# Two row-tiles of x per transfer, and one inverse root for two tiles, at the head of a graph-attention layer

## The chip, the cores and the metric

One Trainium2 chip, the program on its 8 cores. Each core works on its own 1024 tokens with all the weights and exchanges nothing with the others. The time is the device time of the slowest core in microseconds (us).

## The reference

The input is 128 graphs of 64 nodes with 512 channels; each core holds 16 graphs. Everything is float32. The layer is

```python
nx = layernorm(x, ln1_g, ln1_b)
q, k, v = nx @ Wq + bq, nx @ Wk + bk, nx @ Wv + bv      # 8 heads of 64
attn = softmax(where(adj, q k^T / 8, -1e9))
x = x + (attn @ v) @ Wo + bo
nx = layernorm(x, ln2_g, ln2_b)
return x + gelu(nx @ W1 + b1) @ W2 + b2                 # 512 -> 2048 -> 512
```

## The kernel before

The 1024 tokens of a core are 8 tiles of 128 tokens (tiles 0 to 3 are the first half, 4 to 7 the second). A matrix product in float32 quality is made of three products of split operands: each operand has a high part (`_hi`, rounded) and a low part (`_lo`, what the rounding left out), and `split3` multiplies low by high, high by low and high by high. So each weight that lands is split by ScalarE (a copy that rounds, `weight_hi`, `wq_hi_of`) and then by GpSimd or VectorE (a subtraction, `weight_lo`, `wq_lo_of`).

The program is written out by hand for each engine, one list of steps per engine, with semaphores between them. No engine takes its steps in another order than its list. At the head of the program these lists matter:

- SyncE issues nearly all transfers: the four tiles of the first half of x (L292, 256 KB each), the first quarter of Wq (L293), the rest of Wq (L294), Wk (L295), the tiles 4 to 7 of x (L297), Wv (L298), two broadcast rows (L299, L300), the mask (L301), Wo (L302) and the first W1 and W2.
- VectorE makes the first layer norm. For a tile t, `ln_stats` (L712, waits for the landing of the tile), `ln_aggr` (L716, mean and variance), `ln_eps` (L720, adds the epsilon) and `ln_norm` (L725, subtracts the mean and multiplies by the inverse root). The order is: statistics, aggregate and epsilon of tile 0, the same of tile 1, normalisation of 0 and 1, statistics of 2 and 3, aggregates, two epsilons, normalisation of 2 and 3, then `wq_lo_of(0)` (L735).
- GpSimd raises variance plus epsilon to the power -1/2 (`rstd_of`, L326), one column for each tile: four instructions for the first half, one of four columns for the second.
- TensorE transposes each normalised tile in four blocks (`token_transposes`, L1207), and starts `first_queries` (L1039, L1043) once ScalarE has scaled a transposed block of the four tiles (`affine`, L491) and the first quarter of Wq is split. Block k of all four tiles is one 128x512 operand, so ScalarE's first `affine` waits for the last tile's transpose.
- ScalarE splits the weights between its `affine` steps. In its list, `weight_hi(3)`, the split of Wo (L486), stands ahead of `affine(1, 0)`, the first block of the second half, and of everything behind it: the keys (`take_k`, L501) and the fourth query block (`take_q`, L496), which free the PSUM banks that TensorE's next products need.
- TensorE's order is the list `PE_ORDER`. After the four query blocks and the first key block of the first half it holds ("T", 1), the transposes of the second half (L1207 again, on the tile called v in the profile).

Of the kernel before, what the change touches and what calls it, by code (L numbers as in the profile page):

```python
# [14 lines left out]
P = 128  # L15
# [7 lines left out]
TILES = 4  # L23
PAIRS = TILES // 2
GT = TILES * P
NG = TOKENS // GT
NT = NG * TILES
# [53 lines left out]
def units_through(g, j):  # L81
    return UNIT_ORDER.index((g, j)) + 1
# [9 lines left out]
def adj_layer(nc, x_dram, adj, cols_dram, rows_dram, wqkvo, w1, w2, out_dram):  # L92
    x_tiles, out_tiles = (a.rearrange("(n p) d -> n p d", p=P) for a in (x_dram, out_dram))

    ctx = ExitStack()
    with ctx:
# [11 lines left out]
        def sem(name):  # L108
            return ctx.enter_context(nc.semaphore(name))
# [12 lines left out]
        x = sb("x", [P, NT, HID])  # L122
# [91 lines left out]
        def acc_bank(n, tile):  # L214
# [11 lines left out]
        x_loaded = [sem(f"x{t}_loaded") for t in range(NT)]  # L226
# [7 lines left out]
        stats_done, moments_done, var_done, rstd_done, zn_done = (  # L234
            [sem(f"ln{i}_{n}") for i in (1, 2)] for n in ("stats", "moments", "var", "rstd", "zn"))
# [35 lines left out]
        @block.sync  # L271
        def _(sp):
            def load_w1(n):

                if n == 1:
                    sp.wait_ge(u_done, units_through(1, 9))
                elif n == 2:
                    sp.wait_ge(plain_done["C22"], 1)
                elif n > 2:
                    sp.wait_ge(p_done[3], n - 2)  # L280
                sp.dma_start(w1_raw[n % 2][:, 0:4], w1[n]).then_inc(w1_loaded[n % 2], 16)

            def load_w2(n):

                if n < 2:
                    sp.wait_ge(u_done, UNITS)
                else:
                    sp.wait_ge(tile_done[NT - 1], n - 1)
                sp.dma_start(w2_raw[n % 2][:, :, :], w2[n]).then_inc(w2_loaded[n % 2], 16)

            for t in range(TILES):
                sp.dma_start(x[:, t, :], x_tiles[t]).then_inc(x_loaded[t], 16)  # L292
            sp.dma_start(w_raw[0][:, 0], wqkvo[0][:, 0]).then_inc(wq0_loaded, 16)  # L293
            sp.dma_start(w_raw[0][:, 1:KC], wqkvo[0][:, 1:KC]).then_inc(w_loaded[0], 16)  # L294
            sp.dma_start(w_raw[1][:, :, :], wqkvo[1]).then_inc(w_loaded[1], 16)  # L295
            for t in range(TILES, NT):
                sp.dma_start(x[:, t, :], x_tiles[t]).then_inc(x_loaded[t], 16)  # L297
            sp.dma_start(w_raw[2][:, :, :], wqkvo[2]).then_inc(w_loaded[2], 16)  # L298
            sp.dma_start(bv_all[:, :], rows_dram[0].partition_broadcast(P)).then_inc(bv_loaded, 16)  # L299
            sp.dma_start(bo_all[:, :], rows_dram[1].partition_broadcast(P)).then_inc(bo_loaded, 16)  # L300
            sp.dma_start(mask[:, :, :], adj).then_inc(mask_loaded, 16)  # L301
            sp.dma_start(w_raw[3][:, :, :], wqkvo[3]).then_inc(w_loaded[3], 16)  # L302
            load_w1(0)
            load_w2(0)
            load_w2(1)
            load_w1(1)

            sp.wait_ge(x_biased, NT)
            sp.dma_start(b2_all[:, :], rows_dram[2].partition_broadcast(P)).then_inc(b2_loaded, 16)
            for n in range(2, NQ):  # L310
                load_w1(n)
                load_w2(n)
            for t in LAST_TILES:
                if t < TILES:
                    sp.wait_ge(out_done, t + 1)
                else:
                    sp.wait_ge(acc_added, TILES * (NQ - 2) + t + 1)
                sp.dma_start(out_tiles[t], x[:, t, :]).then_inc(stored, 16)
            sp.wait_ge(stored, 16 * NT)

        @block.gpsimd
        def _(pool):
            def rstd_of(ln, first, last, count):

                pool.wait_ge(var_done[ln], count)
                pool.tensor_tensor(rstd[:, ln, first:last], var_eps[:, ln, first:last], minus_half[:, 0:last - first],  # L326
                                   ALU.pow).then_inc(rstd_done[ln], 1)

            def wq_lo_of(c):
                pool.wait_ge(w_hi_done[0], c + 1)  # L330
                pool.tensor_tensor(w_lo[0][:, c, :], w_raw[0][:, c], w_hi[0][:, c, :].bitcast(F32),
                                   ALU.subtract).then_inc(wq_split[c], 1)

            def weight_lo(i, chunks):
                pool.wait_ge(w_hi_done[i], 1)
                pool.tensor_tensor(w_lo[i][:, chunks, :], w_raw[i][:, chunks, :], w_hi[i][:, chunks, :].bitcast(F32),
                                   ALU.subtract).then_inc(w_split[i], 1)

            def fill_neg(n):

                if n > 0:
                    pool.wait_ge(exp_done, n)
                pool.memset(scores[:, :, :, :], NEG).then_inc(neg_filled, 1)
# [58 lines left out]
            def w2_lo_of(n):  # L402
# [6 lines left out]
            pool.wait_ge(filled, 2)  # L409
            pool.affine_select(out=ident[:, :], in_=ident[:, :], compare_op=ALU.not_equal, fill=1.0,  # L410
                               base=0, pattern=[[-1, P]], channel_multiplier=1).then_inc(ident_done, 1)
            rstd_of(0, 0, 1, 1)
            rstd_of(0, 1, 2, 2)
            rstd_of(0, 2, 3, 3)
            rstd_of(0, 3, 4, 4)
            wq_lo_of(1)
            wq_lo_of(2)
            wq_lo_of(3)
            weight_lo(1, slice(0, KC // 2))
            fill_neg(0)  # L420
            rstd_of(0, TILES, NT, TILES + 1)
            weight_lo(3, slice(0, KC))
            bias_x(0)
            bias_x(1)
# [283 lines left out]
        @block.vector  # L708
        def _(dve):
            def ln_stats(t):  # L710
                dve.wait_ge(x_loaded[t], 16)
                dve.bn_stats(stats[:, 0, t, :], x[:, t, :]).then_inc(stats_done[0], 1)  # L712

            def ln_aggr(t):
                dve.wait_ge(stats_done[0], t + 1)
                dve.bn_aggr(moments[:, 0, t, :], stats[:, 0, t, :]).then_inc(moments_done[0], 1)  # L716

            def ln_eps(first, last):
                dve.wait_ge(moments_done[0], last)
                dve.tensor_scalar(var_eps[:, 0, first:last], moments[:, 0, first:last, 1], EPS, None,  # L720
                                  ALU.add).then_inc(var_done[0], 1)

            def ln_norm(t):
                dve.wait_ge(rstd_done[0], min(t, TILES) + 1)
                dve.tensor_scalar(z1[t // TILES][:, t % TILES, :], x[:, t, :], moments[:, 0, t, 0:1], rstd[:, 0, t:t + 1],  # L725
                                  ALU.subtract, ALU.mult).then_inc(zn_done[0], 1)

# [133 lines left out]


            ln_stats(0)
            ln_aggr(0)
            ln_eps(0, 1)
            ln_stats(1)
            ln_aggr(1)
            ln_eps(1, 2)
            ln_norm(0)
            ln_norm(1)  # L870
            ln_stats(2)
            ln_stats(3)
            ln_aggr(2)
            ln_aggr(3)
            ln_eps(2, 3)
            ln_eps(3, 4)
            ln_norm(2)
            ln_norm(3)
            wq_lo_of(0)
# [408 lines left out]
```

## Time and profile before

| | us |
|---|---|
| time before, median of 2 runs (297.7 to 298.24) | 297.97 |
| the profiled execution's own time | 296.0 |
| its span on the slowest core, core 4 | 294.5 |
| spans of the 8 cores | 291.3 to 294.5 |
| TensorE busy on core 4 | 279.3 (95%) |
| VectorE, ScalarE, GpSimd busy on core 4 | 158.6, 143.0, 134.1 |

The span is the time from a core's first to its last instruction; 1.5 us of the profiled execution's own time lie around it. The busy times are sums over all stages; the granted clock of TensorE is 1.000 of its full speed as a mean on all eight cores.

### The profile page before, as it was taken

The page shows a single profiled execution, that of the slowest core. Times are in us where ns is not written, and L with a number is a line of the kernel's source. Part 1 is how long each engine was busy: PE and PEld are TensorE (multiplying, and loading weights), DVE is VectorE, ACT ScalarE, POOL GpSimd, SP SyncE. Part 2 cuts the span into 40 slices and gives each one's busy share as a digit, 9 for nine tenths or more (in the row PEclk, how much of TensorE's full clock was granted, in tenths as well). Part 3 has the DMA queues.
Part 4 walks back from the last instruction along what each step waited for, and adds up shares of the span by engine and source line. Part 5 has one row for each costly group of instructions (what it writes and reads, how often), then busy time and mean ns, then how long its engine had stood idle before and what let it go on. Part 6 is the DMA issues. An engine that isn't in the chain of part 4 may idle for free.

```text
span 294.5 us, 5059 instructions; the slowest of 8 cores (291.3 to 294.5 us)
## 1 busy us (share of the span) xinstructions
PE 279.3 (95%) x1718; PEld 228.2 (78%) x1718; DVE 158.6 (54%) x219; ACT 143.0 (49%) x217; POOL 134.1 (46%) x106
## 2 busy tenths in 40 slices
PE   0699979999999999999999999999999999999995
PEld 0588868888788878868878888888888888888884
DVE  3688398953517998476946243244153342342453
ACT  2375671355570296656855454363465254452410
POOL 2273392065151231767386833925845655453000
PEclk9999999999999999999999999999999999999999
DMA  6999100300003000000102104004004012020024
GB/s 139 281 306 239 48 0 2 142 3 2 1 0 109 3 2 2 0 1 0 37 38 85 60 0 142 0 3 142 0 2 142 2 48 96 0 73 0 1 107 178
DMA packets 6072, 17.96 MB, mean 61 GB/s; under 512 B 800, under 2 KB 928, under 8 KB 5664
## 3 DMA queue, kind: packets, MB, share of 16 engines
q1 hardware_dynamic: 5904, 17.63, 18.9%
q8 instruction: 14, 0.23, 0.3%
q14 instruction: 10, 0.08, 0.1%
q10 hardware_dynamic: 144, 0.02, 0.1%
HBM read 15.55 MB, written 2.10 MB: 60 GB/s over the span
## 4 chain that ended last, share of the span: by engine, by line
PE 84%; DMA 7%; SPq 4%; issue 2%; ACT 2%; DVE 1%; DVEq 0%; ACTq 0%
PE lin L87 8%; PE lin L89 7%; PE lin L88 7%; DMA wo_lo_raw<-in_wqkvo 7%; PE ps_r L87 5%; PE ps_out L87 5%; PE ps_out L89 5%; PE ps_r L88 5%; PE ps_r L89 5%; PE ps_out L88 5%; PE ps_x L87 5%; PE ps_x L89 4%; PE ps_x L88 4%; PE ps_z L89 2%; PE ps_z L88 2%; PE ps_z L87 2%
## 5 line engine op out<-in xcount | busy, mean ns | idle before, releaser
L842 DVE TENSOR_TENSOR x<-ps_r,x 128x512 f32<-128x512 f32 x30 | 20.7, 692 | 55.2 <-PE ps_r L89 55.2
L566 ACT ACTIVATE snaps<-ps_x 128x512 f32<-128x512 f32 x21 | 12.6, 599 | 37.9 <-PE ps_x L89 37.9
L832 DVE TENSOR_TENSOR h_lo<-h_lo_raw,h_hi 128x512 fp32r<-128x512 f32 x32 | 24.1, 758 | 11.3 <-ACT h_hi L588 11.2
L399 POOL TENSOR_TENSOR w_lo<-w_lo_raw,w_hi 128x1024 fp32r<-128x1024 f32 x7 | 16.8, 2401 | 29.0 <-ACT w_hi L537 29.0
L404 POOL TENSOR_TENSOR w_lo<-w_lo_raw,w_hi 128x1024 fp32r<-128x1024 f32 x8 | 19.2, 2397 | 15.7 <-ACT w_hi L541 15.7
L581 ACT ACTIVATE h_lo_raw<-h_lo_raw,cols 128x512 f32<-128x512 f32 x21 | 15.2, 724 | 22.5 <-DVE h_lo_raw L827 22.5
L87 PE MATMUL ps_out<-w_hi,h_lo 128*128 128x512 f32 x64 | 25.0, 391 | 0.3 <-DVE h_lo L832 0.3
L89 PE MATMUL ps_out<-w_hi,h_hi 128*128 128x512 f32 x64 | 24.9, 389 | 0.0
L88 PE MATMUL ps_out<-w_lo,h_hi 128*128 128x512 f32 x64 | 24.9, 389 | 0.0
L326 POOL TENSOR_TENSOR rstd<-var_eps,minus_half 128x1 f32<-128x1 f32 (+1 forms) x13 | 8.7, 670 | 34.6 <-DVE var_eps L801 26.1
L87 PE MATMUL ps_r<-w_hi,h_lo 128*128 128x512 f32 x60 | 23.5, 392 | 0.0
L88 PE MATMUL ps_r<-w_lo,h_hi 128*128 128x512 f32 x60 | 23.4, 389 | 0.0
L89 PE MATMUL ps_r<-w_hi,h_hi 128*128 128x512 f32 x60 | 23.3, 389 | 0.0
L588 ACT ACTIVATE h_hi<-h_lo_raw 128x512 fp32r<-128x512 f32 x32 | 20.1, 632 | 4.0
L394 POOL TENSOR_TENSOR w_lo<-w_lo_raw,w_hi 128x768 fp32r<-128x768 f32 (+1 forms) x8 | 15.3, 1911 | 7.5 <-ACT w_hi L533 6.5
L87 PE MATMUL ps_x<-t_hi,w_lo 128*128 128x512 f32 x42 | 16.3, 389 | 0.0
L88 PE MATMUL ps_x<-t_lo,w_hi 128*128 128x512 f32 x42 | 16.3, 389 | 0.0
L89 PE MATMUL ps_x<-t_hi,w_hi 128*128 128x512 f32 x42 | 16.3, 389 | 0.0
L518 ACT ACTIVATE probT<-ps_probT 64x512 f32<-64x512 f32 x16 | 9.5, 592 | 12.9 <-PE ps_probT L1074 12.6
L827 DVE TENSOR_TENSOR h_lo_raw<-ps_z,snaps 128x512 f32<-128x512 f32 x14 | 9.6, 689 | 11.3 <-ACT snaps L566 10.6
L749 DVE TENSOR_TENSOR nx_lo<-nx_lo_raw,nx_hi 128x512 fp32r<-128x512 f32 x8 | 11.7, 1507 | 4.9 <-ACT nx_lo_raw L491 4.7
L87 PE MATMUL lin<-nx_hi,wk_lo 128*128 128x512 f32 x32 | 12.9, 403 | 1.6 <-ACT qT L496 1.6
(171 smaller groups left out, 752.1 us busy)
## 6 DMA issues: line engine op xcount, KB each, us to landing
w_lo_raw<-in_w SPq DMA_DIRECT2D x16, 512.0 KB, 4.4
x<-in_x SPq DMA_DIRECT2D x8, 256.0 KB, 8.1
out<-x SPq DMA_DIRECT2D x8, 256.0 KB, 2.1
wk_lo_raw<-in_wqkvo SPq DMA_DIRECT2D x1, 1024.0 KB, 13.3
wv_lo_raw<-in_wqkvo SPq DMA_DIRECT2D x1, 1024.0 KB, 12.3
wo_lo_raw<-in_wqkvo SPq DMA_DIRECT2D x1, 1024.0 KB, 19.2
wq_lo_raw<-in_wqkvo SPq DMA_DIRECT2D x1, 768.0 KB, 10.7
wq_lo_raw<-in_wqkvo SPq DMA_DIRECT2D x1, 256.0 KB, 9.0
```

The costliest lines, as they stand in the source:

```text
L87: pe.matmul(out, lhs[1], rhs[0], start=first, stop=False, skip_group_check=resumed)
L88: pe.matmul(out, lhs[0], rhs[1], start=False, stop=False, skip_group_check=resumed)
L89: return pe.matmul(out, lhs[0], rhs[0], start=False, stop=last, skip_group_check=resumed)
L394: pool.tensor_tensor(w1_lo[n % 2][:, part], w1_raw[n % 2][:, part], w1_hi[n % 2][:, part].bitcast(F32), ALU.subtract).then_inc(w1a_split, 1)
L399: pool.tensor_tensor(w1_lo[n % 2][:, 4:8], w1_raw[n % 2][:, 4:8], w1_hi[n % 2][:, 4:8].bitcast(F32), ALU.subtract).then_inc(w1s_split, 1)
L404: pool.tensor_tensor(w2_lo[n % 2][:, :, :], w2_raw[n % 2][:, :, :], w2_hi[n % 2][:, :, :].bitcast(F32), ALU.subtract).then_inc(w2_split, 1)
L566: act.activation(snaps[:, j], ps_x[:, :], ACT.Copy).then_inc(snap_done[j], 1)
L581: act.activation(raw, source, ACT.Gelu, bias=b1_cols[:, m:m + 1]).then_inc(gelu_done[c], 1)
L588: act.activation(hi, raw, ACT.Copy).then_inc(h_hi_done[c], 1)
L749: dve.tensor_tensor(nxT_lo[g][:, k], nxT_raw[g][:, k], nxT_hi[g][:, k].bitcast(F32), ALU.subtract).then_inc(nx_split, 1)
L832: dve.tensor_tensor(lo, raw, hi.bitcast(F32), ALU.subtract).then_inc(h_split[c], 1)
L842: dve.tensor_tensor(x[:, tile], acc_bank(n, tile), x[:, tile], ALU.add).then_inc(acc_added, 1)
```

## The change

The four loads of the first half of x become two, of two tiles each. The semaphore of a load now covers two tiles, so the statistics of tile 0 and of tile 1 both wait for the same landing, and those of tiles 2 and 3 for the second. One `ln_eps` and one `rstd_of` serve two tiles. VectorE's order becomes: statistics of 0 and 1, aggregates, one epsilon, normalisation of 0, statistics and aggregates of 2 and 3, one epsilon, normalisation of 1, 2 and 3. GpSimd has two instructions of two columns where it had four of one. The counts that later waits use are lowered to match.

```diff
-            for t in range(TILES):
-                sp.dma_start(x[:, t, :], x_tiles[t]).then_inc(x_loaded[t], 16)
+            for i in range(PAIRS):
+                sp.dma_start(x[:, 2 * i:2 * i + 2, :],
+                             x_dram[2 * i * P:2 * (i + 1) * P].rearrange("(n p) d -> p n d", p=P)).then_inc(x_loaded[i], 16)
...
-            rstd_of(0, 0, 1, 1)
-            rstd_of(0, 1, 2, 2)
-            rstd_of(0, 2, 3, 3)
-            rstd_of(0, 3, 4, 4)
+            rstd_of(0, 0, 2, 1)
+            rstd_of(0, 2, 4, 2)
...
-            rstd_of(0, TILES, NT, TILES + 1)
+            rstd_of(0, TILES, NT, PAIRS + 1)
...
-                dve.wait_ge(x_loaded[t], 16)
+                dve.wait_ge(x_loaded[t // 2 if t < TILES else t], 16)
...
-                dve.wait_ge(rstd_done[0], min(t, TILES) + 1)
+                dve.wait_ge(rstd_done[0], min(t // 2, PAIRS) + 1)
...
             ln_stats(0)
+            ln_stats(1)
             ln_aggr(0)
-            ln_eps(0, 1)
-            ln_stats(1)
             ln_aggr(1)
-            ln_eps(1, 2)
+            ln_eps(0, 2)
             ln_norm(0)
-            ln_norm(1)
             ln_stats(2)
             ln_stats(3)
             ln_aggr(2)
             ln_aggr(3)
-            ln_eps(2, 3)
-            ln_eps(3, 4)
+            ln_eps(2, 4)
+            ln_norm(1)
             ln_norm(2)
             ln_norm(3)
             wq_lo_of(0)
```

## Rows read from the trace of the kernel before

**Rows 1.** Spans and mean granted TensorE clock, cores 3, 4 and 5.

```profile
core 3: 291.3 us, clock 1.000
core 4: 294.5 us, clock 1.000
core 5: 293.1 us, clock 1.000
```

**Rows 2.** Core 4's chain that ended last (start, us, what), early part.

```profile
12.54 19.21 DMA wo_lo_raw<-in_wqkvo
```

**Rows 3.** Timeline of ScalarE, split of Wo (start, us, what): core 4, then core 5.

```profile
31.84 1.92 ACT L486 ACTIVATE wo_hi<-wo_lo_raw 128x2048 fp32r<-128x2048 f32 x1 [3.13 <-DMA wo_lo_raw<-in_wqkvo]
...
29.09 1.91 ACT L486 ACTIVATE wo_hi<-wo_lo_raw 128x2048 fp32r<-128x2048 f32 x1
```

**Rows 4.** Timeline of TensorE: second-half transposes on cores 3, 4, 5; core 4's later wait.

```profile
28.11 0.38 PE L1207 MATMUL ps_scores<-ident,v 128*128 128x128 f32 x2
...
29.47 0.38 PE L1207 MATMUL ps_scores<-ident,v 128*128 128x128 f32 x2
...
29.95 0.38 PE L1207 MATMUL ps_scores<-ident,v 128*128 128x128 f32 x2
...
38.39 0.47 PE L87 MATMUL lin<-nx_hi,wk_lo 128*128 128x512 f32 x1 [1.55 <-ACT qT L496]
```

**Rows 5.** Timeline of VectorE at the head, core 4.

```profile
4.41 0.69 DVE L712 BATCH_NORM_STATS2 stats<-x 128x6 f32<-128x512 f32 x1 [4.41 <-DMA x<-in_x]
...
6.79 0.55 DVE L725 TENSOR_SCALAR qT<-x,moments,rstd 128x512 f32<-128x512 f32 x1
7.85 0.55 DVE L725 TENSOR_SCALAR qT<-x,moments,rstd 128x512 f32<-128x512 f32 x1 [0.51 <-POOL rstd L326]
8.31 1.28 DVE L712 BATCH_NORM_STATS2 stats<-x 128x6 f32<-128x512 f32 x2
9.80 0.34 DVE L720 TENSOR_SCALAR var_eps<-moments 128x1 f32<-128x1 f32 x2
10.75 1.24 DVE L725 TENSOR_SCALAR qT<-x,moments,rstd 128x512 f32<-128x512 f32 x2 [0.61 <-POOL rstd L326]
```

**Rows 6.** GpSimd's inverse roots: timeline on core 4; L326's group (min/median/max ns).

```profile
6.98 0.76 POOL L326 TENSOR_TENSOR rstd<-var_eps,minus_half 128x1 f32<-128x1 f32 x1 [0.64 <-DVE var_eps L720]
10.10 1.24 POOL L326 TENSOR_TENSOR rstd<-var_eps,minus_half 128x1 f32<-128x1 f32 x2 [2.35 <-DVE var_eps L720]
...
L326 POOL TENSOR_TENSOR rstd<-var_eps,minus_half x13: 540/548/1017, 5.8 to 129.7; 128x1 f32<-128x1 f32 x12, 128x4 f32<-128x4 f32 x1
```

**Rows 7.** SyncE's issues of x, first half, core 4.

```profile
1.06 1.81 SPq L292 DMA_DIRECT2D x<-in_x  x4
```

**Rows 8.** Issue to landing, L292: core 4 tiles 0-1, 1-2, 3; core 5 tiles 0-1.

```profile
DMA to landing us min/median/max: 3.3/3.3/3.4
...
DMA to landing us min/median/max: 3.4/4.5/5.7
...
DMA to landing us min/median/max: 6.0/6.0/6.0
...
DMA to landing us min/median/max: 3.7/3.8/4.0
```

**Rows 9.** Timeline of ScalarE and TensorE up to the first product, core 4.

```profile
12.04 0.63 ACT L482 ACTIVATE wq_hi<-wq_lo_raw 128x512 fp32r<-128x512 f32 x1 [8.99 <-DMA wq_lo_raw<-in_wqkvo]
12.85 1.45 ACT L491 ACTIVATE nx_hi<-ps_scores,cols 128x512 fp32r<-128x512 f32 x2 [0.18 <-PE ps_scores L1207]
13.77 0.77 PE L1039 MATMUL lin<-nx_hi,wq_lo 128*128 128x512 f32 x1 [0.38 <-ACT nx_hi L491]
```

**Rows 10.** First matmul at the shorter duration, timeline of TensorE: core 3, then 5.

```profile
15.63 0.39 PE L1039 MATMUL lin<-nx_hi,wq_hi 128*128 128x512 f32 x1
...
19.06 0.39 PE L1039 MATMUL lin<-nx_hi,wq_lo 128*128 128x512 f32 x1
```

**Rows 11.** Busy time by stretch, core 4: PE, PEld, DVE, ACT, POOL, PEclk, DMA share, GB/s.

```profile
5.00:6.00 1.00, 0.00 (x0) 0.00 (x0) 0.79 (x4) 0.00 (x0) 0.20 (x1) 1.00 0.28 33
```

## The prediction

> **What bounds the kernel now.** I began with the spans of the cores [rows 1], because the metric is the slowest core and this change touches only the first 15 us of each. Core 4 ends at 294.5, core 5 at 293.1, core 3 at 291.3, and all show a full mean clock. TensorE is busy for 95% of core 4's span, so a microsecond counts where TensorE waits, and nowhere else. Next, the chain that ended last on core 4 [rows 2]: its long early piece is no step of the layer norm but the transfer of Wo, issued at 12.54 and landed 19.21 later, at 31.75. ScalarE stands idle for 3.13 before it can split Wo [rows 3], everything behind that split is late, and TensorE waits 1.55 for a query block at 38.39 [rows 4]. On core 5 the split of Wo starts at 29.09 with no wait; Wo was there in time.
>
> So there are two kinds of cores, and the transposes of the second half mark them [rows 4]. TensorE reaches them at 28.11 on core 3 and at 29.95 on core 5. Span minus that time is 263.2 and 263.15: behind this point these cores run alike, and what delays TensorE's head delays their end one for one. On core 4 it is 29.47, and 29.47 + 263.15 = 292.6; the 1.55 of waiting for what hangs on Wo brings it to 294.2, near its 294.5. The slowest core is therefore set by the landing of Wo at 31.75 and has slack on the side of the head: 294.5 - 263.15 = 31.35 is the latest time at which TensorE may reach those transposes before the head, not Wo, sets the end. That is 1.9 later than core 4 does now, and 1.4 later than core 5.
>
> What sets the head itself: the normalisations of the first half on VectorE [rows 5], TensorE's transposes, ScalarE's first scaled block at 12.85, the first product at 13.77 [rows 9]. The first quarter of Wq is there earlier on core 4: its rounding runs from 12.04 to 12.67, and ScalarE then still waits 0.18 for the transposes.
>
> **The change, step by step, on core 4.** (1) The landing. Tile 0 is issued at 1.06 and the four issues take 1.81 [rows 7], so they start about 0.47 apart: 1.06, 1.53, 2.0, 2.45. Tile 0 lands 3.3 after its issue, at 4.36, and its statistics start at 4.41. Tile 1 lands 3.4 after its issue, at 4.93; tile 3 at 2.45 + 6.0 = 8.45 [rows 8]. I let the pair of 512 KB land when its second tile landed, so the statistics start at about 5.0, which is 0.6 later. The bounds: 4.4 (no later than tile 0, if one transfer costs no more than one did), and 7.7, when tile 2 landed (2.0 + 5.7 [rows 8]), if a transfer of this size reaches into the slow stretch behind tile 1. I take 5.0, since the bytes are the same and in the same order. On core 5 tile 1 lands at 1.53 + 4.0 = 5.5 where tile 0 landed at 1.06 + 3.7 = 4.8: 0.7 later.
>
> (2) To the first normalisation. From the start of a pair of statistics to an epsilon there are 9.80 - 8.31 = 1.49 [rows 5]; there the epsilon waits for the first aggregate only, and now it needs the second, so between 0 and 0.2 comes on top; I take 1.65. From the epsilon to GpSimd's start are 10.10 - 9.80 = 0.30. The inverse root of two columns isn't in the trace: one column takes 0.55 and four take 1.02 [rows 6], so those are its bounds, and a straight line between them gives 0.71. From the root's end (6.98 + 0.76 = 7.74) to the normalisation at 7.85 are 0.11. Sum: 1.65 + 0.30 + 0.71 + 0.11 = 2.77, so tile 0 is normalised from 7.8, where it was 6.79. By itself that is hidden: TensorE only transposes the tile, and waits for the others anyway.
>
> (3) The second pair. Behind a normalisation the next statistics start after 8.31 - 7.85 = 0.46, at 8.25. But they now wait for tile 3 too, landed at 8.45, so 8.5. This is the added wait; behind it on VectorE stands the whole rest of the half, and GpSimd's second root and TensorE wait for that. Then 1.65 + 0.30 to the root, beside which the normalisation of tile 1 runs. A root beside a normalisation took 0.76 where 0.55 is the median [rows 5, 6], so I add 0.21 to 0.71. Then 0.11. Tile 2 is normalised from 8.5 + 1.65 + 0.30 + 0.92 + 0.11 = 11.5, where it was 10.75: 0.75 later. Two separate roots (1.24 [rows 6]) have become one of 0.92, so tile 3 follows 0.46 behind and ends at 12.5, where it ended at 10.75 + 1.24 = 11.99.
>
> The row of the root that ran beside a normalisation shows a loss of 0.21, with its end 0.40 behind the normalisation's. The Trainium skill, "SBUF — State Buffer", section "Who interferes with whom", says that GpSimd and a VectorE instruction in a two-port mode exclude each other for the whole instruction, and that a VectorE instruction with at most one SBUF input outside these modes doesn't contend. By full exclusion the old root would have ended 0.11 + 0.55 behind the normalisation (6.79 + 0.55 = 7.34), at 8.0, and it ended at 7.74; by no contention it would have ended at 7.53. The row lies between. The sum would be 0.1 to 0.2 more or 0.2 less by the one or the other.
>
> (4) To the first product. The transposes of tiles 2 and 3 follow one another without a gap, so the start of tile 2 counts: all of it moves by 0.75, the scaled block to 13.6 and the first product to 14.5 [rows 9]. What VectorE owes beside that, the low part of Wq's first quarter, starts when ScalarE's rounding ends at 12.67, and tile 3 ends at 12.5: not late. Its cover was 0.7 wide and is 0.2 now. For core 5 the same sum is its 0.7 for the landing, no wait for tile 3 (about 8.0 there), 0.09 less on the chain from the first statistics to tile 2 (before 10.75 - 4.41 = 6.34; now 2.77 + 0.46 + 1.65 + 0.30 + 0.92 + 0.11 = 6.21): 0.6 later. The bounds on either core: 0.0 if the pair lands like tile 0, 1.0 with a root of 1.02 twice and both epsilons at their later end. An earlier time isn't excluded: 0.1.
>
> (5) What is moved on the queues. SyncE issues two fewer instructions of 0.47, so everything behind is issued up to 0.9 earlier. I cost that at nothing for Wo: it waits 19.21 from its issue to its landing behind some 5 MB in the same queue [rows 2], so its landing follows from bytes, not from its issue. GpSimd loses two roots; the two that stay stand before its first low part of Wq, which waits for ScalarE (later than 14). The counts of the second half's root shift with it; no wait is added there.
>
> **The sum.** TensorE's head is 0.75 later on core 4 and 0.6 on core 5. Core 5 goes to 293.1 + 0.6 = 293.7. Core 4 would reach the second half's transposes at 30.2, still before 31.35, and its end stays with Wo at 294.5; its wait of 1.55 shrinks to about 0.8. The slowest span: 294.5 + 0. With the 1.5 around it that is 296.0, as in the profiled execution; the median of the timed runs is 1.97 above it, so 297.97 + 0 = 298.0.
>
> **The rivals.** *A. The pair lands in the slow stretch (slower).* Between 5 and 6 us the transfer engines are 0.28 busy and move 33 GB/s [rows 11], and tiles 2 and 3 need 5.7 and 6.0 instead of 3.3. If the pair's last pieces fall behind that gap, the first statistics start at 7.7 and the head is 3.3 later on all cores. Core 5 then ends at 293.1 + 3.3 = 296.4, that is 1.9 above 294.5: 299.9. It decides from 1.4 of delay on core 5. Against it: all of tile 1 landed by 4.93, and the pair holds no more bytes.
>
> *B. Wo lands earlier (faster).* If the earlier issues and the larger transfers close the gap of 1 us at 5 to 6 us, all that is queued lands up to 1.0 earlier; core 4 then ends at 293.5 and core 5 at 293.7 becomes the slowest: 0.8 less, 297.2. For it: the gap is real. Against it: x, Wq and Wk had all been issued by then, so late issues did not cause it. The Trainium skill says in "DMA: Bandwidth & Descriptors", section "Rules for kernel authors", that small transfers are to be coalesced into large ones; its fit in "Anatomy of one DMA — SWDGE (gpsimd) path", 2.0 us plus bytes at 436 GB/s, gives an estimate of 3.2 for the pair, which would land at 4.3 on core 4 and make the head no later. The trace's two tiles land 0.57 apart although each takes 3.3 to 3.4, so the fixed part is already overlapped.
>
> *C. Wo lands later, or the clock comes up later.* Wo's landing differs by 2.7 or more between cores (before 29.09 on core 5, 31.75 on core 4), and a new order of requests may move the worst one by 0.7: 298.7. TensorE's matmuls of 512 columns shorten from 0.63 to 0.39, the step from its 1.2 GHz to its 2.4 GHz level, at 15.63 on core 3 and at 19.06 on core 5 [rows 10], so the head differs by over a microsecond from this alone. A core that has both the later head and the latest step ends near core 5's 293.7 plus up to 0.5, still not above 294.5.
>
> *D. The change doesn't do what it says.* If the pair's root and epsilon save what the common landing costs, the head is unmoved; the time is again 298.0.
>
> **Chances.** Hidden on the slowest core (the forecast, with D): 0.62, between 297.5 and 298.5. B 0.13, near 297.2. C 0.17, 298.5 to 299.3. A 0.08, near 299.9. Taking in B and most of C gives 296.9 to 299.3. About 2% (6 us) is what a measurement of this kernel tells from no change; no case reaches it, so within 2% has 0.97, faster 0.01, slower 0.02.
>
> **What the profile of the changed kernel would show.** First statistics near 5.0 on core 4 (step 1 fails above 5.8); one epsilon and one root of about 0.7 per pair (2); the second pair's statistics idle until the landing on the cores where tile 3 is late (3); the first product 0.4 to 1.0 later than 13.77 (4); Wo's split again at 31 to 32 on the slowest core, with a shorter wait of TensorE behind it (5). Cores like 3 and 5 should end 263.15 after their second-half transposes. The prediction is wrong if the slowest core has no wait for Wo, or if Wo's worst landing moves by more than 1 us.

## The result, and the profile after

The changed kernel is 1.0026 times the kernel before, interval [1.0014, 1.0037]: medians of 297.86 and 297.24 over interleaved runs on one chip, 0.26% or some 0.8 us slower. It is no change by the 2% bound, but it is above nothing. In some runs of these kernels, most often in e11 (8 of 11) and e2 (5 of 14), two or more cores showed a lower granted clock, mostly near 0.90, and the time was 15 us or more longer; the ratios and intervals leave these runs out.

The profiled execution took 299.06. Its spans and granted clocks, core by core, against [rows 1]:

```profile
core 0: 294.8 us, clock 1.000
core 1: 293.7 us, clock 0.998
core 2: 293.9 us, clock 1.000
core 3: 294.2 us, clock 1.000
core 4: 297.3 us, clock 0.993
core 5: 295.8 us, clock 1.000
core 6: 293.7 us, clock 1.000
core 7: 293.1 us, clock 1.000
```

Two cores stand out, and for two reasons. Core 5 is late from the first transfer on; core 4 loses its time behind Wo. Only core 4 has a mean clock visibly below 1. Its end is not typical of the changed kernel: 299.06 is the longest of the 35 executions that were counted, and the only one of them whose slowest core has a mean clock below 0.997. In the other 34 the slowest core keeps its clock.

**The landing.** The time from issue to landing of the two transfers of x, core 4 and then core 5, against [rows 8]:

```profile
DMA to landing us min/median/max: 4.7/5.5/6.3
...
DMA to landing us min/median/max: 7.2/8.3/9.4
```

The first is issued at 1.06, so it lands at 5.8 on core 4 and at 8.3 on core 5. VectorE's timeline on core 4, against [rows 5]:

```profile
5.84 1.29 DVE L711 BATCH_NORM_STATS2 stats<-x 128x6 f32<-128x512 f32 x2 [5.84 <-DMA x<-in_x]
...
7.53 0.17 DVE L719 TENSOR_SCALAR var_eps<-moments 128x2 f32<-128x2 f32 x1
...
8.66 0.55 DVE L724 TENSOR_SCALAR qT<-x,moments,rstd 128x512 f32<-128x512 f32 x1 [0.97 <-POOL rstd L327]
9.13 1.28 DVE L711 BATCH_NORM_STATS2 stats<-x 128x6 f32<-128x512 f32 x2
...
12.12 1.00 DVE L724 TENSOR_SCALAR qT<-x,moments,rstd 128x512 f32<-128x512 f32 x2 [0.67 <-POOL rstd L327]
```

the same engine's first statistics on core 5:

```profile
8.37 1.29 DVE L711 BATCH_NORM_STATS2 stats<-x 128x6 f32<-128x512 f32 x2 [8.37 <-DMA x<-in_x]
```

GpSimd's two roots on core 4, against [rows 6]:

```profile
7.85 0.71 POOL L327 TENSOR_TENSOR rstd<-var_eps,minus_half 128x2 f32<-128x2 f32 x1 [6.05 <-DVE var_eps L719]
11.11 0.90 POOL L327 TENSOR_TENSOR rstd<-var_eps,minus_half 128x2 f32<-128x2 f32 x1 [2.55 <-DVE var_eps L719]
```

and the first product on core 4, against [rows 9]:

```profile
15.13 0.77 PE L1036 MATMUL lin<-nx_hi,wq_lo 128*128 128x512 f32 x1 [0.38 <-ACT nx_hi L490]
```

Read the starts as a chain. From the first statistics to the first product there are 15.13 - 5.84 = 9.29. Read in the same two rows of each of the eight cores, this distance is 9.27 to 9.29 on all of them, where core 4 had 13.77 - 4.41 = 9.36 before. So everything from the landing to the first product is as quick as before, a trifle quicker, and the landing alone sets how late the first product is. The first statistics on cores 0 to 7 were at 4.73, 4.66, 4.86, 4.05, 4.41, 4.86, 4.18 and 4.66; they are at 7.59, 5.67, 5.43, 6.82, 5.84, 8.37, 6.46 and 5.95.

**The end.** TensorE's timeline at the transposes of the second half, core 4 and core 5, against [rows 4]:

```profile
29.58 0.38 PE L1204 MATMUL ps_scores<-ident,v 128*128 128x128 f32 x2
...
32.33 0.38 PE L1204 MATMUL ps_scores<-ident,v 128*128 128x128 f32 x2
```

Not all of the lateness arrives here. On core 4 the first product is 1.36 later and these transposes only 0.11; on core 5 it is 3.42 (14.22 to 17.64) and 2.38. Between the two points the matmuls of 512 columns shorten from 0.63 to 0.39. The first row with the shorter duration on core 4, before and after:

```profile
18.58 0.39 PE L1039 MATMUL lin<-nx_hi,wq_lo 128*128 128x512 f32 x1
...
16.84 0.40 PE L1036 MATMUL lin<-nx_hi,wq_lo 128*128 128x512 f32 x1
```

Over all profiles this step comes 0.3 to 5.2 behind the first product, with single tiles and with pairs alike, so nothing shows that the change moves it. Here it came earlier behind a later product, and took back most of core 4's delay.

From the transposes on, core 5 ends 295.8 - 32.33 = 263.5 later: late transposes, late end, one for one, though the 263.15 has become 263.5 on cores that wait for nothing. Core 4 is there at 29.58 and would end at 293.1 by that. What it has instead is a late Wo. ScalarE's split of it and then TensorE's products on core 4, against [rows 3, 4]:

```profile
32.78 1.92 ACT L485 ACTIVATE wo_hi<-wo_lo_raw 128x2048 fp32r<-128x2048 f32 x1 [3.96 <-DMA wo_lo_raw<-in_wqkvo]
...
36.57 0.39 PE L89 MATMUL lin<-nx_hi,wk_hi 128*128 128x512 f32 x1
39.34 0.47 PE L87 MATMUL lin<-nx_hi,wk_lo 128*128 128x512 f32 x1 [2.38 <-ACT qT L495]
...
40.34 0.42 PE L88 MATMUL lin<-nx_lo,wk_hi 128*128 128x512 f32 x1
40.57 0.62 PE L89 MATMUL lin<-nx_hi,wk_hi 128*128 128x512 f32 x1
...
43.55 0.59 PE L87 MATMUL lin<-wv_hi,nx_lo 128*128 128x512 f32 x1
43.98 0.40 PE L88 MATMUL lin<-wv_lo,nx_hi 128*128 128x512 f32 x1
```

and the busy time by stretch there (columns as in [rows 11]; the third number from the right is the granted clock):

```profile
40.00:42.00 2.00, 2.00 (x8) 1.57 (x7) 2.00 (x2) 2.00 (x4) 2.00 (x2) 0.64 0.00 0
42.00:44.00 2.00, 2.00 (x7) 1.51 (x6) 2.00 (x2) 0.51 (x2) 2.00 (x2) 0.51 0.00 0
```

The wait is 2.38 where it was 1.55. Then comes what the profiled execution of the kernel before did not have: from 40.57 to 43.98 the clock is at its 1.2 GHz level and the matmuls take 0.63 instead of 0.39. Their starts are 0.43 apart instead of 0.23, over eight of them: 8 x 0.2 = 1.6 us. 293.1 + 2.4 + 1.6 = 297.1, near the 297.3.

SyncE's issues of x and of Wo on core 4, against [rows 7] and the 12.54 of [rows 2]:

```profile
1.06 0.95 SPq L292 DMA_DIRECT2D x<-in_x  x2
...
11.70 1.26 SPq L303 DMA_DIRECT2D wo_lo_raw<-in_wqkvo  x1
```

Wo is issued 0.84 earlier, and lands 0.9 later.

### The profile page after: what moved, and what is told of

Read it like the earlier page. It is cut to its first block, busy times and chain, and to the rows that moved or that the text cites. A ratio compares the mean times of both kernels' runs of the same rounds, so it can differ in the third digit from the quotient of the medians.

```text
span 297.3 us, 5049 instructions; the slowest of 8 cores (293.1 to 297.3 us)
## 1 busy us (share of the span) xinstructions
PE 279.6 (94%) x1718; PEld 228.4 (77%) x1718; DVE 159.1 (54%) x217; ACT 143.1 (48%) x217; POOL 134.0 (45%) x104
## 4 chain that ended last, share of the span: by engine, by line
PE 87%; DVE 5%; ACT 2%; issue 2%; DMA 2%; POOL 0%; DVEq 0%; ACTq 0%; POOLq 0%
PE lin L87 8%; PE lin L89 7%; PE lin L88 7%; PE ps_r L87 5%; PE ps_out L87 5%; PE ps_r L88 5%; PE ps_out L88 5%; PE ps_r L89 5%; PE ps_out L89 5%; PE ps_x L87 5%; PE ps_x L88 4%; PE ps_x L89 4%; PE lin L1036 3%; PE ps_z L88 2%; PE ps_z L89 2%; PE ps_z L87 2%
## 5 line engine op out<-in xcount | busy, mean ns | idle before, releaser
L327 POOL TENSOR_TENSOR rstd<-var_eps,minus_half 128x1 f32<-128x1 f32 (+2 forms) x11 | 8.0, 725 | 36.1 <-DVE var_eps L800 26.0
L748 DVE TENSOR_TENSOR nx_lo<-nx_lo_raw,nx_hi 128x512 fp32r<-128x512 f32 x8 | 12.8, 1643 | 4.5 <-ACT nx_lo_raw L490 4.3
```

Of the source, the lines that this page charges most:

```text
L748: dve.tensor_tensor(nxT_lo[g][:, k], nxT_raw[g][:, k], nxT_hi[g][:, k].bitcast(F32), ALU.subtract).then_inc(nx_split, 1)
```

## The experiments

Each is compared with the kernel before on its own chip. Three chips were used, with medians before of 295.3 (e1 to e4), 297.24 (e5 to e8) and 295.53 (e9 to e12). A ratio of one chip can't be set beside that of another without care, since the kernel before differs more between them than the change moves it. "T to end" below is a core's span minus the start of its second-half transposes, the 263.15 of the prediction. Two kernels of one chip are set against each other by the quotient of their ratios.

**e1: the transfers alone.** The two transfers of 512 KB and the semaphore's count; VectorE's and GpSimd's order as before.

```diff
-            for t in range(TILES):
-                sp.dma_start(x[:, t, :], x_tiles[t]).then_inc(x_loaded[t], 16)
+            for i in range(PAIRS):
+                sp.dma_start(x[:, 2 * i:2 * i + 2, :],
+                             x_dram[2 * i * P:2 * (i + 1) * P].rearrange("(n p) d -> p n d", p=P)).then_inc(x_loaded[i], 16)
...
-                dve.wait_ge(x_loaded[t], 16)
+                dve.wait_ge(x_loaded[t // 2 if t < TILES else t], 16)
```

> Only the loads of the first half are paired (two transfers of 512 KB); VectorE's order, the four epsilons and the four inverse roots are as before. Theory L (the common landing costs: the pair lands 0.1 to 2.8 us after the time at which the second tile landed alone, 5.3 to 8.3 instead of 4.6 to 5.5): ratio near that of the whole change, 1.0026, between 1.001 and 1.004; first statistics at 5.4 to 8.4, and the second transpose group close behind the first again. Theory O (the new order of VectorE and the common root cost, the landing is hidden): 1.000 within 0.001.

Measured: 1.0088 [1.0074, 1.0103], above both expected ranges, and more than the whole change costs on two other chips (1.0026, and 1.0046 in e5). The whole change alone was not run on this chip; e7 shows what differs between chips. First statistics on cores 0 to 7: 6.00, 7.71, 5.28, 7.92, 5.16, 7.94, 4.98, 7.99. Against the kernel before, the odd cores lose 3.1 to 3.9, the even ones 0.4 to 1.3. T to end is 263.1 to 263.2, unchanged. The transfers alone bring the late landings, and the cost with them.

**e2: the order alone.** The changed kernel with the four transfers of before (the edit of e1, undone).

> Only the order and the common epsilon and root; four transfers of 256 KB as before. Theory L: first statistics at 4.1 to 4.9 as before, the second tile's right behind them, tile 2 normalised 6.2 us after the first statistics' start where it was 6.34, so the first product within 0.2 of before and the ratio 1.000 within 0.001, if anything faster. Theory O: 1.002 to 1.003.

Measured: 1.0018 [1.0004, 1.0031], between the two expected ranges. First statistics at 4.13 to 5.05, first product at 13.78 to 14.34, as before. But T to end is 263.45 to 263.5 on the cores that do not wait for Wo: 0.35 more, as in the changed kernel. What that is, e6 shows.

**e3 and e4: Wo's split behind the keys, in the kernel before and in the changed one.** This should take the wait for Wo off TensorE's path, and with it the cover.

```diff
             take_q(0, 2)
-            weight_hi(3)
...
             take_k(0, 1)
+            weight_hi(3)
             affine(1, 2, nxT_raw, nx_done)
```

> The kernel before with one step of ScalarE moved: the split of Wo from behind the third query block to behind the second key block, so that no key or query waits for Wo's landing. If Wo's landing sets the slowest core in the kernel before, its cores should all end about 263.15 after their second-half transposes, near 291 to 293.3, TensorE's wait of 1.4 to 1.6 us there is gone, and the ratio is 0.995 to 0.998. Rival: the slowest core is set by the head's start or the clock, then 1.000 within 0.001.

> The changed kernel with the same step of ScalarE moved. If Wo's landing covers part of the later head in the changed kernel, the cover is gone here and the change costs more than its 1.0026: against the kernel with only that step moved it should be 1.003 to 1.006 slower, with spans of the cores following their own pair's landing. Rival (the change costs through Wo's landing itself, by a new order of requests): e4 and e3 are equal within 0.001, since neither waits for Wo.

Measured: e3 1.0015 [1.0003, 1.0026], e4 1.0143 [1.0128, 1.0159]. The gain expected of e3 did not come: the move has a cost of its own, T to end 264.4 to 264.6 on all cores, from a new wait. TensorE's timeline of e3, core 0:

```profile
53.64 1.06 PE L1074 MATMUL ps_probT<-ident,expd 128*128 128x128 f32 x8 [1.32 <-DVE expd L779]
```

So e3 says nothing of what Wo costs the kernel before. The pair still tells one thing: both kernels carry that wait, neither waits for Wo ahead of it, and the change now costs 1.0143 / 1.0015 = 1.0128, two to four times what e4 was expected to show. With Wo in its place it costs 1.0026 and 1.0046, but on other chips; e7 and e8 make the comparison on one.

**e5: the whole change again**, on the second chip.

> The whole change again, unedited, beside the two runs that follow on one chip. Loads alone cost 1.0088 and the order alone 1.0018 against the kernel before. If the two simply add up and the first comparison's 1.0026 was another chip's, it comes to 1.008 to 1.012; if the new order takes back part of what the loads cost, below the loads alone: 1.002 to 1.007.

Measured: 1.0046 [1.0025, 1.0066]. First statistics 4.59, 8.65, 5.13, 8.62, 5.01, 8.23, 7.34, 4.79. Here the slowest cores, 3 and 5 (296.9), have a late head and no wait for Wo: 33.42 + 263.5 on core 3.

**e6: the order alone, with VectorE's list as long as before.** e2 with two one-column instructions that nobody reads, in the place of the two that the change took out.

```diff
+            for i in range(2):
+                dve.wait_ge(filled, 2)
+                dve.tensor_scalar(pad[:, i:i + 1], minus_half[:, i:i + 1], EPS, None, ALU.add)
             ln_stats(0)
             ln_stats(1)
```

> The order alone, with two one-column instructions on VectorE (each with a wait that has long been met) at the head of its list, which run while it still waits for x. In the order alone and in the whole change the reciprocal of the third softmax starts 0.36 later behind its sum of rows than before, TensorE waits 0.46 for it, and every core's span less its second-half transposes is 263.45 to 263.5 instead of 263.15. Theory F (a refill of VectorE's instruction stream falls there, since the list is two instructions and two waits shorter): the difference is gone, 263.1 to 263.2, and the ratio falls from 1.0018 to about 1.0005. Rival (the new order shifts VectorE against GpSimd, and the pair meet there): unchanged, 263.45 and 1.0018.

Measured: 1.001 [0.9975, 1.0045], which decides nothing. T to end does: 263.15 on core 0 and 263.12 on core 7, the old value. The 0.35 sits between the second row sum of the softmax and its reciprocal. VectorE's timeline on core 0, first of the kernel before:

```profile
95.63 1.22 DVE L775 TENSOR_REDUCE row_sum<-expd 128x16 f32<-128x1024 f32 x1 [0.26 <-ACT expd L509]
96.95 0.25 DVE L777 RECIPROCAL row_inv<-row_sum 128x16 f32<-128x16 f32 x1
```

then of the changed kernel, with TensorE's wait that follows from it:

```profile
97.96 1.22 DVE L774 TENSOR_REDUCE row_sum<-expd 128x16 f32<-128x1024 f32 x1 [0.26 <-ACT expd L508]
99.64 0.25 DVE L776 RECIPROCAL row_inv<-row_sum 128x16 f32<-128x16 f32 x1 [0.46 <-DVE row_sum L774]
...
101.48 1.06 PE L1071 MATMUL ps_probT<-ident,expd 128*128 128x128 f32 x8 [0.46 <-DVE expd L778]
```

and of e6:

```profile
96.16 1.22 DVE L774 TENSOR_REDUCE row_sum<-expd 128x16 f32<-128x1024 f32 x1 [0.26 <-ACT expd L508]
97.48 0.25 DVE L776 RECIPROCAL row_inv<-row_sum 128x16 f32<-128x16 f32 x1
```

From start to start: 1.32, 1.68, 1.32. Neither instruction was touched; what stands at the very head of the list decides it. The added steps are two instructions, two waits and a tile of two columns. Which of them it takes, and by what means, is not shown.

Cores 3 and 5 of e6 waited long for Wo, and they repeat what core 4 did in the changed kernel. TensorE's timeline and a stretch of core 3:

```profile
38.60 0.47 PE L87 MATMUL lin<-nx_hi,wk_lo 128*128 128x512 f32 x1 [2.86 <-ACT qT L495]
```

```profile
39.00:41.00 2.00, 2.00 (x7) 1.54 (x6) 2.00 (x3) 2.00 (x5) 2.00 (x2) 0.52 0.00 0
```

A wait of 2.86, and then the 1.2 GHz level again, with the four small transfers of before; core 5 waited 2.75, with the same fall. Core 6 waited nearly as long as core 4 of the changed kernel, 2.36, and kept its clock. Its timeline and stretch:

```profile
38.38 0.47 PE L87 MATMUL lin<-nx_hi,wk_lo 128*128 128x512 f32 x1 [2.36 <-ACT qT L495]
...
39.00:41.00 2.00, 2.00 (x11) 1.64 (x10) 2.00 (x2) 2.00 (x4) 2.00 (x2) 1.00 0.00 0
```

So this fall of the clock belongs to a long wait for Wo, not to the change, and the length of the wait alone does not decide it: 2.38 brought it on one core and 2.36 did not on another.

**e7 and e8: Wo's transfer ahead of the two broadcast rows and the mask**, in the kernel before and in the changed one. This removes the wait for Wo by an earlier landing.

```diff
             sp.dma_start(w_raw[2][:, :, :], wqkvo[2]).then_inc(w_loaded[2], 16)
+            sp.dma_start(w_raw[3][:, :, :], wqkvo[3]).then_inc(w_loaded[3], 16)
...
-            sp.dma_start(w_raw[3][:, :, :], wqkvo[3]).then_inc(w_loaded[3], 16)
```

> The kernel before with SyncE's transfer of Wo issued ahead of the two broadcast rows and the mask. No engine's list is touched. If Wo's landing sets the slowest core of the kernel before, Wo lands about 2 to 3 us earlier (28 to 29.5 instead of up to 31.8), no core waits for it longer than 0.5, and every span is 263.15 behind its second-half transposes; ratio 0.996 to 0.999. Rival: the bytes are served in such an order that Wo lands as late as before; 1.000.

> The whole change with the same move of Wo's transfer. If Wo's landing hides part of the later head in the changed kernel, its cost against the kernel with only that move is larger than the whole change's own cost on this chip, by the 0.5 to 1.5 us that the slowest Wo-bound core had in hand. Rival: the cost is the same, since the slowest core of the changed kernel is one whose head is late, not one whose Wo is late.

Measured: e7 0.9929 [0.9901, 0.9956], e8 1.0051 [1.0032, 1.0071]. In e7 no core waits for Wo: its split starts at 29.04 on core 4, right behind the work ahead of it, T to end is 263.1 to 263.2 on all cores, and the spans close up to 291.8 to 293.0. ScalarE's timeline of e7, core 4:

```profile
29.04 1.92 ACT L486 ACTIVATE wo_hi<-wo_lo_raw 128x2048 fp32r<-128x2048 f32 x1
```

With Wo out of the way the change costs 1.0051 / 0.9929 = 1.0123, against 1.0046 with it, on the same chip. That is what the cover of Wo was worth: nearly two thirds of the cost, or 2.3 us where at most 1.5 was expected. e7 beats both kernels.

The wait itself is not all that the cover hides. In 14 of the 26 executions of the kernel before that were counted on this chip, its slowest core has a mean clock of 0.992 to 0.994, as core 4 had behind its long wait; their median is 297.67, that of the other twelve 296.02. On the chip of e1 to e4 this is so in 1 of 22, on that of e9 to e12 in 7 of 25. With Wo issued first (e7 to e10 and e12) it is so in none of 47, and in the changed kernel in 1 of 47. So on a chip where the kernel before often falls, the change looks cheap. These executions have no trace of their own; that they waited for Wo is read from the clock and from e7.

**e9 and e10: one pair only**, on top of e7.

```diff
-            for t in range(TILES):
-                sp.dma_start(x[:, t, :], x_tiles[t]).then_inc(x_loaded[t], 16)
+            sp.dma_start(x[:, 0:2, :], x_dram[0:2 * P].rearrange("(n p) d -> p n d", p=P)).then_inc(x_loaded[0], 16)
+            for t in range(2, TILES):
+                sp.dma_start(x[:, t, :], x_tiles[t]).then_inc(x_loaded[t], 16)
...
-                dve.wait_ge(x_loaded[t], 16)
+                dve.wait_ge(x_loaded[0 if t < 2 else t], 16)
```

e10 is the mirror of it: tiles 0 and 1 by themselves, 2 and 3 in one transfer.

> On top of the kernel with Wo's transfer moved ahead (0.9929 of the kernel before, no core waits for Wo): tiles 0 and 1 in one transfer, tiles 2 and 3 in two, VectorE's order as before. Theory P (the first pair's landing is what costs): in each pair of neighbouring cores (0 and 1, 2 and 3, ...) one starts its statistics at 4.6 to 6 and the other at 7 to 8.6; the cost against the kernel with only Wo moved is 0.008 to 0.013. Rival (two transfers of 512 KB back to back are needed for it, the second one taking the engines from the first): the cost is below 0.004, with all first statistics below 6.

> The same base, with tiles 0 and 1 in two transfers and tiles 2 and 3 in one. Theory P: first statistics at 3.8 to 4.9 on all cores; the second pair's statistics wait at most some tenths, so the cost is within 0.002. Rival (any transfer of 512 KB lands late on one core of two): the second pair lands at 9 to 11 there, and the cost is 0.003 or more.

Measured: e9 1.0065 [1.004, 1.0089], e10 0.9954 [0.9935, 0.9974]. Against their own base (e12, below) 1.0108 and 0.9997: the first pair carries the whole cost of the transfers, the second none. The second pair of e10 lands at 7.46 to 8.79, much as tile 3 does in e12 (7.58 to 8.50). The first statistics of e9, VectorE's timeline on core 0 and then core 1:

```profile
5.08 0.69 DVE L713 BATCH_NORM_STATS2 stats<-x 128x6 f32<-128x512 f32 x1 [5.08 <-DMA x<-in_x]
...
7.97 0.69 DVE L713 BATCH_NORM_STATS2 stats<-x 128x6 f32<-128x512 f32 x1 [7.97 <-DMA x<-in_x]
```

and what the transfers of cores 0, 1, 4 and 5 move between 2.5 and 4.5 us (busy time by stretch; the last number is GB/s):

```profile
2.50:4.50 2.00, 0.00 (x0) 0.00 (x0) 0.00 (x0) 0.57 (x2) 0.00 (x0) 1.00 0.85 292
...
2.50:4.50 2.00, 0.00 (x0) 0.00 (x0) 0.00 (x0) 0.57 (x2) 0.00 (x0) 1.00 0.75 198
...
2.50:4.50 2.00, 0.00 (x0) 0.00 (x0) 0.00 (x0) 0.57 (x2) 0.00 (x0) 1.00 0.73 177
...
2.50:4.50 2.00, 0.00 (x0) 0.00 (x0) 0.00 (x0) 0.57 (x2) 0.00 (x0) 1.00 0.85 295
```

Cores 0 and 5 get 292 and 295 GB/s and start at 5.08 and 5.72; their neighbours 1 and 4 get 198 and 177 and start at 7.97 and 7.46. In the kernel before the same stretch has 235 to 317 GB/s on the eight cores. In the six profiled kernels whose first transfer is a pair, the later of two neighbours always has less: 110 to 207, against 248 to 341. That a core gets less in this stretch is not enough by itself, though: in e12, with single tiles, core 7 has 206 beside 303 on core 6, and starts at 4.68.

**e11: the clock at the start.** e7 with 34 transposes of the identity on TensorE before the first tile, and 10 before tile 2. Nothing reads their output.

```diff
+            def keep_busy(n):
+                for i in range(n):
+                    pe.transpose(lin[3][:, 0:P], ident[:, :], ident[:, :])
...
+                    if g == 0 and t == 2:
+                        keep_busy(10)
...
             pe.wait_ge(ident_done, 1)
+            keep_busy(34)
             token_transposes(0)
```

> The same base, with 34 transposes of the identity on TensorE ahead of the first tile and 10 between tiles 1 and 2, into a PSUM bank that is not yet used; they add no result. A try at a faster version: TensorE's matmuls of the first query block then run at the 2.4 GHz level (0.39) from the start, where before they ran at 0.63 until 15 to 19 us. The head is then held by GpSimd's and VectorE's splits, so I expect the slowest core's second-half transposes near 28.5 instead of 29.9, and 0.002 to 0.005 less than the kernel with only Wo moved. Rival: the level falls again in the wait for the tiles, or the splits and the second half's landing hold it all: no gain.

Measured: 0.9934 [0.9902, 0.9967] on three runs, 293.62 to 293.85, against a median of 294.27 for e12. The intervals overlap, so whether a busy TensorE before the first product gains anything isn't decided. In its profile, read on cores 4 to 7, the shorter duration comes right behind the first product on cores 5 and 7 (by 14.31), but on 4 and 6 only at 17.0 and 17.3, as the rival said; the second-half transposes start at 27.75 to 29.71, against an expected 28.5 for the latest.

**e12: e7 again**, as base of the third chip.

> The base of the three runs above, the kernel before with only Wo's transfer moved, again, as their reference on this chip: 0.990 to 0.996 of the kernel before.

Measured: 0.9957 [0.9939, 0.9975], 294.27; spans 291.2 to 292.9. It beats the kernel before a second time, by less where that one is itself quicker.

## Why the prediction was right and where it was wrong

It said no change, because Wo's landing, not the head, sets the slowest core and covers a later head. The cover is real (e7 and e8: 1.0046 with it, 1.0123 without; e3 and e4 have 1.0128 on another chip), and the time stayed within 2%. The cover was too small for what came, and so 0.26% to 0.46% were left.

That 297.86 lies so close to the forecast 298.0 is luck. The forecast was added to 297.97, the median of two runs, and more runs of the kernel before give 297.24. A base 0.7 too high stood in for a cost of that size that was forecast at nothing.

**Step 1 failed**: "I let the pair of 512 KB land when its second tile landed". The statistics were forecast at 5.0 on core 4, with 5.8 as the mark of failure; they start at 5.84 there and at 8.37 on core 5. In the six profiled kernels whose first transfer is a pair, the earlier of two neighbouring cores (0 and 1, 2 and 3, and so on) starts at 4.59 to 6.00 and the later one at 6.46 to 8.65, in all 24 pairs. With single tiles, in eight profiled kernels, no two neighbours are more than 0.97 apart and no core is later than 5.05; their second tile lands at 4.43 to 5.76. So the earlier neighbour does what step 1 said, and the later one doesn't. The landing of the later one is Rival A's price (7.7), on one core of two where I put it on all of them. It isn't Rival A's mechanism: there is no gap that its last pieces fall behind. Between 5 and 6 us core 5 of the changed kernel moves 168 GB/s (the last number), where it moved 55 before and core 4 the 33 of [rows 11]:

```profile
5.00:6.00 1.00, 0.00 (x0) 0.00 (x0) 0.00 (x0) 0.00 (x0) 0.00 (x0) 1.00 0.72 168
```

The argument against A, "the pair holds no more bytes", was no argument, since the bytes were not divided evenly. The time is that of the slowest of eight cores, so a late neighbour sets it. Over the executions, the spans of neighbours differ by 0.8 in the median of e12 and by 2.65 in that of e8, and each core is the later one in some.

I had weighed the advice of the Trainium skill, "DMA: Bandwidth & Descriptors", section "Rules for kernel authors", to make large transfers of small ones. By the estimate from its fit in "Anatomy of one DMA — SWDGE (gpsimd) path", which is for transfers that GpSimd issues, while SyncE issues these, the pair would have landed at 4.3 on core 4. It landed at 5.8, and in the median of the later neighbours its statistics start past 7.5: the trace disagrees, and Rival B, to which this belonged, did not come. In its "HBM Reference", section "Specifications (TRN2)", the Trainium skill says that two cores share a memory domain and that each gets about 358 GB/s when both stream. A pairing by neighbours fits; the even shares don't in the 2 us at the start, with 292 beside 198 and 295 beside 177 in e9. That the domain is what the neighbours contend for is not shown.

**Steps 2 and 3 held in size.** From the first statistics to the first normalisation 8.66 - 5.84 = 2.82 (forecast 2.77), the root 0.71 as the straight line had it. From the second pair to tile 2's normalisation 12.12 - 9.13 = 2.99 (2.98), the root beside a normalisation 0.90 (0.92). The wait for tile 3 did not show on any core of that execution, where the first pair is late enough to hide the second; in e5 it shows on core 0, whose first pair is early: the second statistics wait 0.81. On core 4 the statistics at 9.13 are the usual 0.47 behind the normalisation at 8.66.

**Step 4** had the distances right up to the first product and inherited the landing: the first product is 1.36 later on core 4 and 3.42 on core 5 (forecast 0.75 and 0.6). The 0.09 that the chain was to save is a slip, since the working beside it gives 6.34 - 6.21 = 0.13; from the first statistics to tile 2's normalisation 12.12 - 5.84 = 6.28 were measured, 0.06 less.

**From there to the second-half transposes** the sum carried the delay over whole, and that failed: core 4 was to be there at 30.2 and is there at 29.58, with a first product later than forecast. On core 4 the matmuls shortened over 1 us earlier than before (16.84 against 18.58 in the rows), more than the delay that the change was to bring. Rival C had named this step of the clock, but only as something to be added.

**Step 5**: the earlier issue of Wo gave nothing, as said: 0.84 earlier, landed 0.9 later.

**The sum, and Rival C.** C's place was real: on core 4 of the profiled execution Wo landed 0.9 later. But I had the rest of it wrong twice. A longer wait costs more than itself, since the clock falls behind it (1.6 us on core 4), which the 1.55 of waiting before did not bring; "still not above 294.5" was wrong there. And the head alone passes 294.5 on core 5 (295.8) and in e5 (296.9). My rule that the slowest core must be the one with Wo held in one of two profiled executions of the change, and that one is the longest of its 35; what the median pays is the late head.

**Not foreseen at all**: 0.35 us behind the second-half transposes on every core. Seen in e2, e4, e5 and e8, all with the shorter list, and gone in e6; e1, e9 and e10, whose list is as long as before, never had it.

What stays open: why one neighbour loses, and why a pair at the start of the program does this and a pair behind two single tiles doesn't. A first transfer of another size wasn't tried, nor the pair on one core alone, which would tell whether the neighbour is needed for it.

## What to carry to other kernels

With all cores loading at once, be wary of a large first transfer that compute waits for: here one of 512 KB cost 1.1% where nothing hid it, and two of 256 KB did not. The second pair could be joined at no cost (e10), and at no gain. A slack that another wait provides may be read from one execution, but it must cover the latest of all cores: ask for the spread of the new transfer over the cores, not for its typical landing. And put the large transfer that is waited for ahead of the small ones that aren't: moving one line was worth 0.4% to 0.7% here, more than this change moved.

## What the runs showed of the hardware

- With a transfer of 512 KB as the first of the program, the first statistics start up to 4.1 us apart on two neighbouring cores (4.59 and 8.65 in e5); with two of 256 KB, at most 0.97.
- Behind a wait of TensorE of 2.38 (the changed kernel), 2.75 or 2.86 (e6) the granted clock fell to the 1.2 GHz level for some 3 us; behind the 1.55 of [rows 4] and a 2.36 of e6 it did not, and the mean clock of those cores stayed at 1.000.
- GpSimd's power of two columns takes 0.71, between the 0.55 of one and the 1.02 of four [rows 6].
- Two VectorE instructions fewer at the head, with their waits, start a reciprocal some 90 us further on 0.36 later behind its row sum; two idle ones undo it.
- With two broadcast rows and a mask ahead of it, Wo lands too late on some cores; with them behind it no TensorE waits for it, in the profiles of e7 to e10 and e12.
